# The last expert layer of a two-layer tower: every token through every expert, against tokens dispatched to slots

### Which function is being tuned?

```python
xt = layernorm(h).reshape(1024, 128)
shared = silu(xt @ sw1) * (xt @ sw3) @ sw2                 # 128 -> 256 -> 128
scores = xt @ gate_w.T                                     # 8 experts
_, idx = top_k(scores + biases, 2)
topv, _ = top_k(scores, 2)
p = sigmoid(topv);  p = p / sum(p)
h8 = silu(einsum('td,edh->eth', xt, w1)) * einsum('td,edh->eth', xt, w3)
y = einsum('eth,ehd->etd', h8, w2)
out = einsum('te,etd->td', einsum('tk,tke->te', p, one_hot(idx, 8)), y) + shared
h = h + out
```

### Which lines change?

The shared expert stays dense, tile by tile of 128 tokens, now in plain float32. The others work on dispatched tokens. For each half, VectorE finds the two experts of each token, TensorE counts ranks with a triangular matrix, and VectorE turns them into slot numbers: each expert has a tile of 128 slots of its own, and what does not fit goes to one of seven overflow tiles whose expert is read at run time. GpSimd scatters the normalised rows to the slots in DRAM by indirect DMA, 8 of 128 rows for each half; the 15 tiles are loaded back, transposed, put through their expert (four products, silu, product, two products), stored to DRAM, and GpSimd gathers two rows for each token by 8 more indirect DMAs. VectorE adds them with their shares.

```diff
-            def split_w13(e):
...
+            def scatter(hf):
+                g.wait_ge(xs_zero, 16 * HALVES)
+                g.wait_ge(slot_rdy, hf + 1)
+                for i in range(HT):
+                    for k in range(2):
+                        g.indirect_dma_start(xs[hf], bass.IndirectOffsetOnAxis(ap=slot[:, hf, k, i:i + 1], axis=0),
+                                             xn[:, hf, i], None).then_inc(scattered[hf], 16)
+
+            def gather(hf):
+                for b in range(Y_BUFS):
+                    g.wait_ge(ys_st[b], 16 * (hf + 1) * TILES // Y_BUFS)
+                for i in range(HT):
+                    for k in range(2):
+                        g.indirect_dma_start(yg[:, hf, k, i], None, ys[hf],
+                                             bass.IndirectOffsetOnAxis(ap=slot[:, hf, k, i:i + 1], axis=0)
+                                             ).then_inc(gathered[hf][i], 16)
+
+            scatter(0)
             gate_power(2, 0, 2)
+            scatter(1)
             gate_power(3, 1, 2)
+            gather(0)
+            gather(1)
...
+            def load_slots(hf):
+                sp.wait_ge(scattered[hf], 16 * 2 * HT)
+                for i, (j0, j1) in enumerate(XS_PARTS):
+                    sp.dma_start(xs_sb[:, hf, j0:j1], xs[hf][j0 * P:j1 * P, :].rearrange("(j p) d -> p j d", p=P)
+                                 ).then_inc(xs_ld[hf][i], 16)
+
+            def store_slots(r):
+                hf, j = r // TILES, r % TILES
+                sp.wait_ge(y1_ev, S_TILES + r + 1)
+                sp.dma_start(ys[hf][j * P:(j + 1) * P, :], ysb[:, r % Y_BUFS]).then_inc(ys_st[r % Y_BUFS], 16)
...
             project(1, 1)
+            pe.wait_ge(z_ev, 4 * 4)
+            transposes(6, 0)
             project(1, 2)
-            transposes(6, 0)
+            logits(6, 0, m1_gate)
             project(1, 3)
...
+            def slots_product(r):
+                hf, j = r // TILES, r % TILES
+                pe.wait_ge(xs_ld[hf][part_of(j)], 16)
+                if r >= 2:
+                    pe.wait_ge(xs_ev, r - 1)
+                pe.transpose(bank[3 + r % 2][:, 0:P], xs_sb[:, hf, j], ident[:]).then_inc(xs_mm, 1)
...
+            def w13_product(q):
...
+                if q >= 3:
+                    pe.wait_ge(hid1_rdy, q - 2)
+                w = weights_of(q)
+                for c in range(4):
+                    ins = pe.matmul(bank[q % 3][:, c * P:(c + 1) * P], w[:, c * P:(c + 1) * P], x, start=True, stop=True)
+                ins.then_inc(h1_mm, 1)
...
+                for c in range(2):
+                    ins = pe.matmul(bank[5 + q % 2][:, 0:D], hid1[:, q % 3, c * P:(c + 1) * P],
+                                    w[:, (4 + c) * P:(5 + c) * P], start=c == 0, stop=c == 1)
                 ins.then_inc(y1_mm, 1)
...
+            for r in range(R_TILES):
+                if r + 3 < R_TILES:
+                    slots_product(r + 3)
+                if r + 2 < R_TILES:
+                    w13_product(S_TILES + r + 2)
+                w2_product_of(S_TILES + r)
...
+            def slots(hf):
+                v.wait_ge(rank_mm, hf + 1)
...
+                step(v.tensor_tensor(place[:], rank, late[:], ALU.add))
...
+                    v.tensor_reduce(slot[:, hf], places[:], AX.X, ALU.add).then_inc(slot_rdy, 1)
...
+            def collect(hf):
+                for i in range(HT):
+                    ti = hf * HT + i
+                    v.wait_ge(gathered[hf][i], 16 * 2)
+                    step(v.scalar_tensor_tensor(h[:, ti], yg[:, hf, 0, i], share[:, ti, 0:1], h[:, ti],
+                                                ALU.mult, ALU.add))
+                    v.scalar_tensor_tensor(h[:, ti], yg[:, hf, 1, i], share[:, ti, 1:2], h[:, ti],
+                                           ALU.mult, ALU.add).then_inc(summed, 1)
...
+            residual(7, 1, [bank[2], bank[6]], av_mm, 2, av_hb, av_ev, range(1))
+            choose(0)
+            residual(7, 1, [bank[2], bank[6]], av_mm, 2, av_hb, av_ev, range(1, 2))
+            gated(0)
+            slots(0)
...
+                if r == TILES + 11:
+                    collect(0)
+            collect(1)
```

More of the change, by code:

```diff
@@ L60 @@
 B2_ROWS = P
+W_COLS = 6 * P
+OVER = HC * 2 // P - 1
+TILES = E0 + OVER
+SHARED = E0
+W_BUFS = 4
+Y_BUFS = 5
 def build(nc, t, out):
@@ L95, in build @@
         m0_beta = sb("m0_beta", [E0, D])
-        m1_w13 = sb("m1_w13", [P, E1, 4, P])
-        m1_w2 = sb("m1_w2", [P, E1, 2, D])
+        m1_w = sb("m1_w", [P, E1, W_COLS])
+        over_w = sb("over_w", [P, W_BUFS, W_COLS])
         ident = sb("ident", [P, P])
@@ L134, in build @@
         b2x = sb("b2x", [B2_ROWS, E0, D], F32R)
[L135 to L141, removed]
         h = sb("h", [P, NT, D])
@@ L180, in build @@
         comb0 = sb("comb0", [P, E0, NT])
-        comb1 = sb("comb1", [P, E1, NT])
+        tri = sb("tri", [P, P])
+        limits_i = sb("limits_i", [P, E0, 3], I32)
+        limits = sb("limits", [P, E0, 3])
+        ends_i = sb("ends_i", [P, HT, E0], I32)
+        ends = sb("ends", [P, HT, E0])
+        over_at_i = sb("over_at_i", [P, E0], I32)
+        over_at = sb("over_at", [P, E0])
+        nth_i = sb("nth_i", [P, OVER, E0], I32)
+        nth = sb("nth", [P, OVER, E0])
+        idf = sb("idf", [P, NT, 2])
+        chosen = sb("chosen", [P, HALVES, 2, HT, E0])
+        count = sb("count", [P, HALVES, HT, E0])
+        over = sb("over", [P, E0, 3])
+        over_n = sb("over_n", [P, E0])
+        over_sum = sb("over_sum", [P, E0 + 1])
+        over_base = sb("over_base", [P, E0])
+        late = sb("late", [P, HT, E0])
+        place = sb("place", [P, HT, E0])
+        places = sb("places", [P, 2, HT, E0])
+        slot = sb("slot", [P, HALVES, 2, HT], U32)
+        ended = sb("ended", [P, OVER, E0])
+        over_e = sb("over_e", [P, HALVES, OVER], I32)
+        share = sb("share", [P, NT, 2])
+        nothing = sb("nothing", [P, D])
+        xs_sb = x_place[:, 0:HALVES * TILES * D].rearrange("p (f j d) -> p f j d", j=TILES, d=D)
+        yg = x_place[:, HALVES * TILES * D:HALVES * (TILES + 2 * HT) * D].rearrange("p (f k i d) -> p f k i d", k=2, i=HT,
+                                                                                  d=D)
+        xsT = sb("xsT", [P, 3, P])
+        sa = sb("sa", [P, 3, 2 * P])
+        hid1 = sb("hid1", [P, 3, 2 * P])
+        ysb = sb("ysb", [P, Y_BUFS, D])
+        xs = [nc.dram_tensor(f"xs{hf}", (TILES * P, D), F32).ap() for hf in range(HALVES)]
+        ys = [nc.dram_tensor(f"ys{hf}", (TILES * P, D), F32).ap() for hf in range(HALVES)]
         hid0 = x_place[:, 0:2 * HC].rearrange("p (a c) -> p a c", c=HC)
@@ L247, in build @@
         gate_exp = sem("gate_exp")
-        comb1_rdy = sem("comb1_rdy")
         comb_rdy = sem("comb_rdy")
@@ L278, in build @@
         av_ev = sem("av_ev")
[L279 to L282, removed]
+        h1_mm = sem("h1_mm")
         silu_rdy = sem("silu_rdy")
@@ L285, in build @@
         y1_mm = sem("y1_mm")
-        y1_two = sem("y1_two")
-        acc_rdy = sem("acc_rdy")
-        acc_two = sem("acc_two")
+        y1_ev = sem("y1_ev")
+        count_rdy = sem("count_rdy")
+        rank_mm = sem("rank_mm")
+        slot_rdy = sem("slot_rdy")
+        over_rdy = sem("over_rdy")
+        xs_zero = sem("xs_zero")
+        scattered = [sem(f"scattered{hf}") for hf in range(HALVES)]
+        XS_PARTS = ((0, 2), (2, 6), (6, 11), (11, TILES))
+        xs_ld = [[sem(f"xs_ld{hf}_{i}") for i in range(len(XS_PARTS))] for hf in range(HALVES)]
+        over_ld = [sem(f"over_ld{b}") for b in range(W_BUFS)]
+        xs_mm = sem("xs_mm")
+        xs_ev = sem("xs_ev")
+        ys_st = [sem(f"ys_st{b}") for b in range(Y_BUFS)]
+        gathered = [[sem(f"gathered{hf}_{i}") for i in range(HT)] for hf in range(HALVES)]
+        summed = sem("summed")
         out_st = sem("out_st")
@@ L304, in build @@
         Q_BANKS, Z_BANKS = (4, 5, 1), (4, 5, 6, 7)
-        U0, U1 = HALVES * E0, HALVES * E1
+        U0 = HALVES * E0
+        S_TILES = HALVES * HT
+        R_TILES = HALVES * TILES
+        Q_TILES = S_TILES + R_TILES
         ON_ACT = (1, 7)
@@ L311, in y0, with part_of @@
             return bank[u % 3]
[L313 to L318, removed]
+        def part_of(j):
+            return next(i for i, (j0, j1) in enumerate(XS_PARTS) if j < j1)
         @blk.sync
@@ L341, in _ @@
             sp.dma_start(m0_gamma[:], t["m0_gamma"].unsqueeze(0).broadcast_to([P, E0, D])).then_inc(gamma_ld, 16)
-            for dst, name in ((m1_w13, "m1_w13"), (m1_w2, "m1_w2")):
-                sp.dma_start(dst[:], t[name]).then_inc(m1_ld, 16)
+            sp.dma_start(m1_w[:], t["m1_w"].rearrange("e p k -> p e k")).then_inc(m1_ld, 16)
+            sp.wait_ge(consts, 1)
+            for hf in range(HALVES):
+                sp.dma_start(xs[hf].rearrange("(j p) d -> p j d", p=P),
+                             nothing[:].unsqueeze(1).broadcast_to([P, TILES, D])).then_inc(xs_zero, 16)
```

(275 more changed lines are left out.)

23 lines of the change are left out of this document (removed).

### Where does the old version spend its time?

The page is one execution under the profiler, slowest core; times in us unless marked ns, Lnnn a source line. Parts: engine busy times, 40 slices in busy tenths (PEclk is TensorE's granted clock), DMA queues, the critical chain, the costliest instruction groups (busy, mean ns, idle before and its releaser), DMA issues.

```text
span 221.2 us, 3987 instructions
## 1 busy us (share of the span) xinstructions
PE 197.1 (89%) x1362; PEld 171.7 (78%) x1362; DVE 149.3 (67%) x498; ACT 103.3 (47%) x302; POOL 81.4 (37%) x100
## 2 busy tenths in 40 slices
PE   0793997769999979997999999999999999999994
PEld 0793896669888758874769898889998889988894
DVE  0178367767896999778889727965554886455554
ACT  2000178935979977993945645332332322223320
POOL 5138129638284656547999512200000200000000
PEclk9999699979999999999999999999999999999999
DMA  5959991000000000000000000000000001000001
GB/s 150 415 190 413 402 420 61 1 0 3 0 1 3 1 1 0 3 0 4 0 0 3 0 3 1 0 0 3 1 0 3 0 0 47 3 0 0 1 3 47
DMA packets 3444, 12.10 MB, mean 55 GB/s; under 512 B 456, under 2 KB 1760, under 8 KB 2912
## 3 DMA queue, kind: packets, MB, share of 16 engines
q1 hardware_dynamic: 3088, 11.67, 13.8%
q10 hardware_dynamic: 336, 0.17, 0.3%
HBM read 11.32 MB, written 0.52 MB: 54 GB/s over the span
## 4 chain that ended last, share of the span: by engine, by line
PE 66%; DVE 11%; ACT 10%; DMA 4%; issue 4%; POOL 2%; DVEq 0%; ACTq 0%; POOLq 0%
PE bank L993 14%; PE bank L695 10%; PE bank L697 10%; PE bank L696 10%; PE bank L941 6%; DVE xn L1058 3%; PE bank L816 3%; DMA x_all<-in_x 3%; DVE x_all L1201 2%; PE bank L929 2%; ACT sqy L603 2%; PE bank L706 2%; PE bank L909 2%; DMA gru_w<-in_gru_w 2%; PE bank L843 1%
## 5 line engine op out<-in xcount | busy, mean ns | idle before, releaser
L679 ACT ACTIVATE gru<-bank 128x512 f32<-128x512 f32 x36 | 21.5, 598 | 56.2 <-PE bank L697 56.2
L993 PEld LDWEIGHTS bank<-m_w,gru 128*128 128x128 f32 x288 | 34.6, 192 | 2.0 <-issue 0.7
L993 PE MATMUL bank<-m_w,gru 128*128 128x128 f32 x288 | 35.0, 275 | 0.1
L1301 DVE TENSOR_TENSOR gru<-gru,bank 128x512 f32<-128x512 f32 x36 | 24.5, 686 | 13.9 <-PE bank L697 9.7
L1313 DVE SCALAR_TENSOR_TENSOR h<-bank,comb,h 128x128 f32<-128x128 f32 x72 | 20.3, 345 | 15.5 <-PE bank L993 15.4
L469 POOL TENSOR_TENSOR h<-h,x_all 128x512 f32<-128x512 f32 x15 | 19.2, 1280 | 12.7 <-DVE x_all L1201 9.1
L718 PE MATMUL bank<-x_all 128*128 128x128 f32 x96 | 15.5, 332 | 7.3 <-DMA x_all<-in_x 6.9
L718 PEld LDWEIGHTS bank<-x_all 128*128 128x128 f32 x96 | 14.9, 244 | 7.7 <-issue 7.4
L392 POOL TENSOR_TENSOR rstd<-ve,expo 128x4 f32<-128x4 f32 x8 | 8.5, 1067 | 30.1 <-DVE ve L1031 29.9
L603 ACT ACTIVATE sqy<-bank 128x128 f32<-128x128 f32 x64 | 16.8, 280 | 5.3 <-PE bank L816 5.3
L428 POOL TENSOR_TENSOR gw<-base_e,gwt 128x4 f32<-128x4 f32 (+1 forms) x4 | 5.3, 1330 | 36.7 <-DVE gwt L1329 36.6
(11 more groups left out here) (201 smaller groups left out, 458.1 us busy)
## 6 DMA issues: line engine op xcount, KB each, us to landing
m_w<-in_m_w SPq DMA_DIRECT2D x1, 2304.0 KB, 15.1
x_all<-in_x SPq DMA_DIRECT2D x1, 1536.0 KB, 7.1
x_all<-in_x SPq DMA_DIRECT2D x1, 1152.0 KB, 8.6
m_w<-in_m_w SPq DMA_DIRECT2D x1, 1152.0 KB, 17.3
m_w<-in_m_w SPq DMA_DIRECT2D x2, 512.0 KB, 4.8
x_all<-in_x SPq DMA_DIRECT2D x1, 768.0 KB, 6.1
att_w<-in_wkT SPq DMA_DIRECT2D x1, 516.0 KB, 5.3
att_w<-in_wqT SPq DMA_DIRECT2D x1, 512.0 KB, 4.5
```

What stands on the lines that cost most here:

```text
L679: act.activation(sa[:, q % 3], bank[q % 3][:], ACT.Silu).then_inc(silu_rdy, 1)
L993: ins = pe.matmul(y1(u, i)[:, i * D:(i + 1) * D], hid1[:, u % 2, c, i * P:(i + 1) * P], m1_w2[:, e, c], start=c == 0, stop=c == 1)
L1301: v.tensor_tensor(hid1[:, u % 2, c], sa[:, r], bank[3 + r][:], ALU.mult).then_inc(hid1_rdy, 1)
```

### How fast was the old version?

| | |
|---|---|
| time of the profiled execution | 223.03 us |
| its span | 221.2 us |
| TensorE matmul busy | 197.1 us (89%) |
| VectorE busy | 149.3 us (67%) |
| ScalarE busy | 103.3 us (47%) |
| GpSimd busy | 81.4 us (37%) |
| share of TensorE in the chain of work that ended last | 66% |
| TensorE busy from 160 to 200 us | 40.00 us |

### Did it help?

Slower: a run takes 7.1% more time than it did.

The changed kernel takes 240.0 us (median of 4 runs, 238.15 to 241.74) against 223.4 us before: a ratio of 1.071, 95% interval 1.0652 to 1.0769. It is 16.7 us slower where 21 us less was forecast. The profiled execution took 241.03 us with a span of 239.3 us.

What follows compares the result with a forecast made beforehand. Scatter and gather, not TensorE, were to bound the end: slots at 139 us, loaded at 151.5, 30 tiles to 183.5, then drain, stores, gather and adds to 200 us of span; 202 us predicted, range 188 to 217.

Steps and rivals of the forecast that it cites:

- the loads of the overflow tiles' weights: Before the overflow tiles' products: no term for these loads; the 30 tiles were summed at 32 us, ending at 183.5.
- a tile costs TensorE 0.85 us: Slot tiles on TensorE: 0.85 us each from 0.12 us per float32 product; 1.05 us with hand-offs, 30 tiles 32 us.
- it would not bound the end: End of the kernel: bound by scatter and gather, not by TensorE.
- the latencies of dispatch: Around the slot tiles: a chain of latencies that no engine's throughput hides, from slot numbers through scatter and load to gather.
- Slot numbers: Before the scatter: some 25 short steps from transposes to slot numbers, from 129.4 us, with slots at 139 us.
- Eight indirect DMAs: Scatter and gather: 10.4 us for eight, the middle between bounds of 5.6 and 15.2 us.
- The first tile: Start of the slot tiles: scatter landed at 149.5 us, slots loaded at 151.5 us.
- The tail: After the last tile: drain 1.5, its store 1.9, gather 10.4, adds 0.7 and output store 2 us.
- Half clock at the first tiles: Pause before the first tile: a clock drop could cost some 2 us, counted within the range.
- The price of 240 us: Strongest way to slower: serial indirect DMAs, 5 us more at each end, and tiles paced at 2 us, 28 more; slower 0.11.

### Why was the prediction wrong?

The kernel was forecast at 202 us, faster; it took 240.0 us, slower by 16.7.

**The main cause of the outcome, and the first step that failed: the loads of the overflow tiles' weights, which the forecast put at nothing.** Its sum had 30 tiles that follow each other, 1.05 us each, and gave no reason for leaving out what fourteen of them need first: their expert's weights (384 KB) from DRAM, into four buffers. A buffer is asked for again only when the tile that used it is done, and TensorE wants it 2 us later (tile 8 is done at 173.9 us, tile 12's products could start at 175.75); such a load lands 4.1 us after its issue (median). The first one went out at 177.64 us only, because SyncE had first to read the second half's expert numbers and to issue loads and stores that stood before it; how much of the cost was this delay stays open, since with the numbers read earlier the kernel took 238.7 us, within the spread of the changed kernel's runs. It was not all: in the second half no numbers are read before the reloads, and TensorE still stood for 3.6 and 1.7 us. TensorE takes its work in order, so the next tiles wait behind it, and with them the freeing of the next buffer. It stood still for 7.1, 2.4, 3.6 and 1.7 us, 14.8 in all, and was slower each time for a while behind the wait (after the first, 2.04 and 0.85 us for what takes 0.89 and 0.45, at a granted clock of 0.57), which cost another 3.8 us. With seven buffers, and nothing else of weight changed, the kernel took 224.3 us: 15.7 of the 16.7 us are gone. A reload then serves the other half: the buffer of the first half's first overflow tile is free at 174.1 us and wanted at 192.5. The 3 us between the 18.6 us of waits and slow clock and the measured gain came back as waits for VectorE's copies of the results. The loads' traffic is a small part: with the overflow tiles run through weights already in SBUF, the kernel took 221.5 us, 2.8 us less than with seven buffers. And these loads are not the whole miss: without the waits, 224.3 us is still 22 us above the forecast.

**The second step that failed, a term that was mis-sized: "a tile costs TensorE 0.85 us".** The forecast took 35.0 us over 288 as the price of a float32 product of 128 columns, 0.12 us. But 288 are instructions, and each product is two of them (in the kernel after, 64 products of one line show as 128). A tile costs 0.89 + 0.45 + 0.11 = 1.45 us, against the 1.05 us that was allowed with hand-offs: 30 times 0.40 = 12 us. So TensorE, of which the prediction said that it would not bound the end, still sets the pace of the tiles: from 164 to 175.2 us it is busy without a gap, and the hand-offs between the engines cost nothing there.

**The step that held, near enough: the latencies of dispatch.** Slot numbers were forecast for 139 us and came at 139.0. Eight indirect DMAs were put at 10.4 us, midway between two bounds; the eight scatters, 1.26 us apart, took 13.2 us (139.84 to 153.04, with a last landing of 4.1 us), the last eight gathers some 11.3 (224.94 to 236.3). The first tile began at 155.1 us in place of 151.5. The tail, from the last product to the end, was forecast at 16.5 us and took 17.7.

**Half clock at the first tiles.** The prediction allowed 2 us for it within its range, outside its sum. After the pause before the first slots the granted clock is 0.63 from 155.1 to 164 us, half speed for most of it; the first three tiles' products took 2.07, 1.71 and 1.65 us in the chain in place of 0.89, 2.8 us in all. The kernel with seven buffers shows the same 0.63 there, so this is apart from the waits for weights.

The terms add up for the profiled execution: 200 us of span forecast, + 12 for the tiles, + 14.8 for waits, + 6.6 for the clock, + 3.6 for the first tile, + 1.2 for the tail is 238.2, with 1.1 us left over to the 239.3 measured.

**The range's other side.** The price of 240 us that was given for the slower outcome came out by chance: it was put on indirect DMAs that go one after another and on hand-offs that pace a tile at 2 us. Neither happened.

**Why less work is not less time here.** Before, 18 dense units kept TensorE busy from 133.3 to 218.3 us, and the output was out 2.9 us later. After, the tiles wait until 155.1 us for scatter and load, and the end comes 17.7 us after the last product. In the profiled execution with seven buffers, without the waits for weights, 20.0 us pass from the layer's first product to the first tile (135.6 to 155.6), the tiles take 50.3 us (to 205.9) and the tail 17.7: 88.0 us, against the 87.9 us of before (133.3 to 221.2). Part of it is that a tile became dearer. Before, one expert on 512 tokens took some 4.55 us, here from one unit's products back to the tokens' width to the next unit's:

```profile
205.48 1.95 PE L993 MATMUL bank<-m_w,gru 128*128 128x128 f32 x16
...
210.02 1.95 PE L993 MATMUL bank<-m_w,gru 128*128 128x128 f32 x16
```

That is 1.14 us for 128 tokens; a slot tile of 128, in plain float32 and with its transposition, takes 1.45. What would bring the gain is fewer tiles: with the fourteen overflow tiles left out, and with them what does not fit into an expert's first 128 slots, the kernel took 204.8 us. The seven per half are there for the worst case of any routing, and each costs its 1.45 us whether its slots are filled or not.

### What carries over to other kernels?

Before dividing a row's busy time by its count, check what one count is: a product in the program may be two instructions in the profile. A dispatch pays for its padding as if it were work, and for its latencies at both ends, once for each chain of scatter, load, store and gather. A buffer ring must be deep enough that the time from "freed" to "wanted" is longer than issue and landing of a load (here it was 1.9 us against 4.1); in an in-order engine one late buffer delays the freeing of the next.

### What did the runs show of the hardware?

- Indirect DMAs of 128 rows of 512 bytes leave GpSimd 1.26 us apart (0.96 us each and 0.30 us between). A gather lands in 2.5 us; a scatter took 3.7 us (median) in the kernel that loads weights meanwhile, and 2.4 us in the kernel without overflow tiles and their loads. The Trainium skill, "DMA: Bandwidth & Descriptors", section "Anatomy of one DMA — SWDGE (gpsimd) path", fits 2.0 us plus bytes over 436e3; by that, an estimate of 2.15 us for 64 KB. The gathers come near it, the scatters under load do not.
- SyncE spent 4.3 us on seven expert numbers (the fifth store's issue ends at 169.06 us, the next load is issued at 173.40), 0.62 us each, and the stores behind it in its queue waited. The Trainium skill, "DMA: Bandwidth & Descriptors", section "Latency and other measured facts", gives about 600 ns as the floor of such a read from memory to a register; this trace agrees.
- TensorE's granted clock fell to half (1.2 of 2.4 GHz) around the longer pauses: it was 0.74 in the first wait, 0.57 over the tile behind it, 0.63 over the first tiles and 1.00 in the steady stretch. After the waits of 7.1 and 3.6 us the eight products' instructions of a tile took up to 2.04 and 1.70 us in place of 0.89, after those of 2.4 and 1.7 us 1.13. Pauses of like length did not end alike: before the first tile TensorE stood for 2.1 us in the kernel with all weights in SBUF and for 2.0 us in the one without overflow tiles; the first three tiles' products then took 1.34, 1.71 and 1.32 us in the one, 1.16, 0.89 and 0.89 in the other.
